# Perceiver block: normalisation and value spreading of the lane attentions on ScalarE, 16-bit integer rounding of weights, new step places

### What does this kernel compute?

```python
x = x + L0_xattn(layernorm(x), ctx)   # causal cross attention, 16 heads of 16: the causal mask leaves 32 keys
x = x + L0_attn(layernorm(x))         # self attention at given offsets, position bias, sigmoid gate
x = x + L0_ffn(layernorm(x))          # quantised: weights to 4 bits in blocks of 32, activations to 16 bits
x = x + L1_xattn(layernorm(x), ctx)   # full cross attention, 257 keys
x = x + L1_attn(layernorm(x))         # causal self attention plus a bias from Pluecker lines
x = x + L1_ffn(layernorm(x))          # gated, hidden width 1024

def lpbq_dequant(w):                  # the weights of L0_ffn
    wb = w.reshape(O, I // 32, 32)
    s = maximum(max(abs(wb), axis=-1, keepdims=True) / 7, 1e-12)
    return (clip(round(wb / s), -8, 7) * s).reshape(O, I)
```

### What was edited?

In all three lane attentions, and in the normalisation of L1_xattn, the normalised tile xn is written by ScalarE as x * rstd + (-mean * rstd) instead of by VectorE; GpSimd makes the extra factor nmr with two more small instructions. The spread values (vbd, 128x1024) of X0 and A0 and of A1 are written by four ScalarE instructions of 128x256 instead of one GpSimd instruction. The weights' quotient is written as int16, which rounds it, and the separate rounding step (adding MAGIC) goes. All steps get new slots.

```diff
 # ScalarE
+            def a_scale(kind, l, n):
+                act.wait_ge(s["nmr_ready"], tile(n, l))
+                af(xn[l], xl[:, n - NORM[kind], l, :], ACT.Identity, scale=rstd[l][:, :], bias=nmr[l][:, :])\
+                    .then_inc(s["xn_ready"], 1)
+            def a_spread_values(kind, l, n):
+                act.wait_ge(s["v_turned"], tile(n, l))
+                to = vbd[l].rearrange("p c (r e) -> p c r e", e=HD)
+                for j in range(J):
+                    r = af(to[:, :, j, :], vq[l].rearrange("p (c e) -> p c e", e=HD), ACT.Identity,
+                           scale=(half4 if kind == A0 else mask4)[:, j:j + 1])
+                r.then_inc(s["v_spread"], 1)
-                attention(X0, [(3, a_xnT), (5, a_keys), (5, a_values), (10, a_exp), (12, a_pT), (16, a_oT)]),
-                attention(A0, [(3, a_xnT), (5, a_keys), (5, a_values), (5, a_gate), (10, a_exp), (12, a_pT)])])
+                attention(X0, [(0, a_scale), (2, a_xnT), (4, a_keys), (7, a_values), (9, a_spread_values),
+                               (10, a_exp), (12, a_pT), (17, a_oT)]),
+                attention(A0, [(1, a_scale), (3, a_xnT), (4, a_keys), (5, a_values), (7, a_gate),
+                               (9, a_spread_values), (10, a_exp), (11, a_pT)])])
+            def c_scale(t):
+                act.wait_ge(s["nmr_ready"], N1 + t + 1)
+                act.wait_ge(s["xnT_ready"], N1 + t)
+                af(c_xn, x[:, t, :], ACT.Identity, scale=c_rstd[:, :], bias=c_nmr[:, :]).then_inc(s["xn_ready"], 1)
...
-                attention(A1, [(3, a_xnT), (4, a_lines), (4, a_values), (14, a_keys), (19, a_exp), (21, a_pT),
-                               (25, a_oT)])])
+                attention(A1, [(3, a_scale), (3, a_xnT), (8, a_lines), (9, a_values), (11, a_spread_values),
+                               (17, a_keys), (22, a_exp), (24, a_pT), (27, a_oT)])])
 # TensorE
-            steps_0 = [(2, p_turn), (4, p_project), (8, p_scores), (11, p_turn_probs), (13, p_values), (15, p_turn_out),
-                       (17, p_out)]
+                attention(X0, "x0", [(2, p_turn), (5, p_project), (10, p_scores), (12, p_turn_probs),
+                                    (14, p_values), (16, p_turn_out), (19, p_out)]),
+                attention(A0, "a0", [(3, p_turn), (5, p_project), (9, p_scores), (11, p_turn_probs), (13, p_values),
+                                    (15, p_turn_out), (18, p_out)])])
-                attention(A1, "a1", [(2, p_turn), (4, p_project), (13, p_slots), (16, p_scores), (20, p_turn_probs),
-                                     (22, p_values), (24, p_turn_out), (26, p_out)])])
+                attention(A1, "a1", [(2, p_turn), (5, p_project), (14, p_slots), (17, p_scores), (20, p_turn_probs),
+                                    (22, p_values), (25, p_turn_out), (27, p_out)])])
 # VectorE
-            def d_scale(kind, l, i, n):
-                dve.wait_ge(s["rstd_ready"], tile(n, l))
-                v.tensor_scalar(xn[l], xl[:, i, l, :], mv[l][:, 0:1], rstd[l][:, :], ALU.subtract, ALU.mult)\
-                    .then_inc(s["xn_ready"], 1)
-                    v.tensor_tensor(w, w, wi.broadcast_to(W_PART), ALU.mult).then_inc(w_divided, 1)
-            def d_w_round(kind, m, i, n):
-                if m < 3:
-                    w, wm, ws, wi = w_part(m, i)
-                    dve.wait_ge(w_divided, 3 * i + m + 1)
-                    v.tensor_scalar(w, w, MAGIC, None, ALU.add).then_inc(w_rounded, 1)
+                    v.tensor_tensor(w_int[m][:, :, :], w, wi.broadcast_to(W_PART), ALU.mult).then_inc(w_rounded, 1)
-                    v.scalar_tensor_tensor(w, w, -MAGIC, ws.broadcast_to(W_PART), ALU.add, ALU.mult)\
-                        .then_inc(wT_quant, 1)
+                    v.tensor_tensor(w, w_int[m][:, :, :], ws.broadcast_to(W_PART), ALU.mult).then_inc(wT_quant, 1)
-                attention(X0, [(0, d_norm), (1, d_scale), (6, d_keys), (6, d_turn_values), (9, d_mask), (9, d_max),
-                               (9, d_shift), (11, d_sums), (14, d_norm_out), (18, d_add)]),
-                attention(A0, [(0, d_norm), (1, d_scale), (6, d_keys), (6, d_turn_values), (9, d_mask),
-                               (9, d_max), (9, d_shift), (11, d_sums), (14, d_norm_out),
-                               (16, d_gate_out), (18, d_add),
-                               (2, d_w_max), (3, d_w_scale), (4, d_w_inverse), (8, d_w_divide), (12, d_w_round),
-                               (15, d_w_multiply), (19, d_f_stats)], enter_a0)])
+                attention(X0, [(0, d_norm), (7, d_keys), (8, d_turn_values), (9, d_mask), (10, d_max),
+                               (11, d_shift), (12, d_sums), (14, d_norm_out), (18, d_add)]),
+                attention(A0, [(0, d_norm), (1, d_w_max), (4, d_w_scale), (6, d_keys), (7, d_w_inverse),
+                               (7, d_turn_values), (8, d_mask), (9, d_max), (10, d_shift), (10, d_w_divide),
+                               (11, d_sums), (12, d_norm_out), (16, d_gate_out), (16, d_w_multiply), (17, d_add),
+                               (19, d_f_stats)], enter_a0)])
-                attention(A1, [(0, d_norm), (1, d_scale), (4, d_slots), (6, d_turn_values), (9, d_lines), (15, d_keys),
-                               (18, d_mask), (18, d_max), (18, d_shift), (20, d_sums), (23, d_norm_out),
-                               (27, d_add)])])
+                attention(A1, [(0, d_norm), (4, d_slots), (8, d_turn_values), (10, d_lines), (16, d_keys),
+                               (18, d_mask), (18, d_max), (18, d_shift), (19, d_sums), (24, d_norm_out),
+                               (27, d_add)])])
 # GpSimd: the same two additions also in c_rsqrt
                 p.tensor_scalar(vare[l][:, :], mv[l][:, 1:2], EPS, None, ALU.add).then_inc(s["vare_ready"], 1)
+                p.tensor_scalar(nmr[l][:, :], mv[l][:, 0:1], -1.0, None, ALU.mult).then_inc(s["vare_ready"], 1)
...
+                p.tensor_tensor(nmr[l][:, :], nmr[l][:, :], rstd[l][:, :], ALU.mult).then_inc(s["nmr_ready"], 1)
-            run_lanes(pool, SLOTS0, [attention(kind, [(0, b_rsqrt), (2, b_bias), (7, b_values)]) for kind in (X0, A0)])
+                attention(X0, [(4, b_rsqrt), (15, b_bias)]),
+                attention(A0, [(0, b_rsqrt), (9, b_bias)])])
-                (0, b_rsqrt), (2, b_bias), (8, lambda kind, l, i: lines(l, i)),
-                (10, b_values), (11, lambda kind, l, i: lines_unit(l, i))])])
+                attention(A1, [(0, b_rsqrt), (8, lambda kind, l, i: lines(l, i)), (8, b_bias),
+                               (14, lambda kind, l, i: lines_unit(l, i))])])
```

More of the change, by code:

```diff
@@ L137, in perceiver @@
         rstd = [sb(f"rstd{l}", [P, 1]) for l in range(NL)]
+        nmr = [sb(f"nmr{l}", [P, 1]) for l in range(NL)]
         nmx = [sb(f"nmx{l}", [P, H]) for l in range(NL)]
@@ L173, in perceiver @@
         W_PART = [P, 48 // NT, 32]
+        w_int = [sb(f"w_int{m}", W_PART, I16) for m in range(3)]
         f_stats4 = f_stats.rearrange("p (i l) c -> p i l c", l=NL)
@@ L199, in perceiver @@
         c_stats, c_mv, c_ve, c_rstd = sb("c_stats", [P, 6]), sb("c_mv", [P, 2]), sb("c_ve", [P, 1]), sb("c_rstd", [P, 1])
+        c_nmr = sb("c_nmr", [P, 1])
         HALF, QUAD = BLK // 2, 4 * BLK
@@ L253, in perceiver @@
         ctxk_in = lanes("ctxk_in")
-        names = ("stats_ready mv_ready vare_ready rstd_ready xn_ready xnT_ready xnT_copied x_biased "
+        names = ("stats_ready mv_ready vare_ready rstd_ready nmr_ready xn_ready xnT_ready xnT_copied x_biased "
                  "qk_ready v_ready k_masked qT_copied v_copied v_turned v_spread scores_ready scores_masked max_ready scores_shifted "
@@ L284, in link @@
             eng.wait_ge(chain, links[chain])
-        w_max, w_scale, w_inverse, w_divided, w_rounded = map(
-            sem, ("w_max", "w_scale", "w_inverse", "w_divided", "w_rounded"))
+        w_max, w_scale, w_inverse, w_rounded = map(sem, ("w_max", "w_scale", "w_inverse", "w_rounded"))
         wT_quant, wT_turned, wT_copied = sem("wT_quant"), sem("wT_turned"), sem("wT_copied")
@@ L600, in attention @@
                          for at, step in steps])
-            steps_0 = [(2, p_turn), (4, p_project), (8, p_scores), (11, p_turn_probs), (13, p_values), (15, p_turn_out),
-                       (17, p_out)]
-            run_lanes(pe, SLOTS0, [attention(X0, "x0", steps_0), attention(A0, "a0", steps_0)])
+            run_lanes(pe, SLOTS0, [
+                attention(X0, "x0", [(2, p_turn), (5, p_project), (10, p_scores), (12, p_turn_probs),
+                                    (14, p_values), (16, p_turn_out), (19, p_out)]),
+                attention(A0, "a0", [(3, p_turn), (5, p_project), (9, p_scores), (11, p_turn_probs), (13, p_values),
+                                    (15, p_turn_out), (18, p_out)])])
             for l in range(NL):
@@ L957, in attention @@
                 return (lambda: None,
```

(41 more changed lines are left out.)

### Where does the old version spend its time?

The page is one execution under the profiler, slowest core; times in us unless marked ns, Lnnn a source line. Parts: engine busy times, 40 slices in busy tenths (PEclk is TensorE's granted clock), DMA queues, the critical chain, the costliest instruction groups (busy, mean ns, idle before and its releaser), DMA issues.

```text
span 1717.7 us, 32453 instructions
## 1 busy us (share of the span) xinstructions
PE 1491.3 (87%) x12556; PEld 1142.5 (67%) x12556; DVE 955.5 (56%) x1988; ACT 601.5 (35%) x1505; POOL 526.6 (31%) x597
## 2 busy tenths in 40 slices
PE   4888877795499999999996677769999999999999
PEld 3766665442387777777774455546886886887787
DVE  3889999548835555565564577744323423422432
ACT  2444343457635555454542222222221221221211
POOL 2444333000014765764542788830000000000000
PEclk9999899898699999999996899979999999999999
DMA  7000000000103133135110000011340341242140
GB/s 266 20 12 2 1 0 1 1 0 0 39 3 140 43 135 140 37 140 202 37 31 1 1 2 0 0 44 40 131 172 13 130 171 55 91 167 98 67 148 13
DMA packets 49499, 111.37 MB, mean 65 GB/s; under 512 B 4240, under 2 KB 6800, under 8 KB 46864
## 3 DMA queue, kind: packets, MB, share of 16 engines
q1 hardware_dynamic: 49424, 110.36, 18.3%
HBM read 99.86 MB, written 10.49 MB: 64 GB/s over the span
## 4 chain that ended last, share of the span: by engine, by line
PE 67%; DVE 18%; issue 5%; POOL 4%; ACT 4%; DMA 1%; SPq 0%; DVEq 0%; POOLq 0%; ACTq 0%
PE ps L824 21%; PE ps L477 12%; PE ps L670 7%; PE ps L676 6%; PE ps L483 4%; PE ps L696 4%; PE ps L875 3%; DVE R L1477 3%; PE ps L648 3%; PE ps L707 2%; DVE amax L1354 2%; POOL lrn L1789 1%; DVE R L1177 1%; DVE nmx L1224 1%; DVE R L1215 1%
## 5 line engine op out<-in xcount | busy, mean ns | idle before, releaser
L824 PE MATMUL ps<-R 128*128 128x256 f32 x1792 | 388.6, 379 | 3.5 <-DVE R L1609 3.5
L824 PEld LDWEIGHTS ps<-R 128*128 128x128 f32 x1792 | 340.0, 190 | 52.3 <-issue 6.5
L477 PE MATMUL ps<-R 128*128 128x128 f32 (+1 forms) x1344 | 312.8, 394 | 6.2 <-DVE R L1350 3.7
L477 PEld LDWEIGHTS ps<-R 128*128 128x128 f32 x1344 | 195.4, 199 | 122.2 <-issue 113.6
L1734 POOL TENSOR_TENSOR R<-R,c_inv 128x1024 f32<-128x1024 f32 x64 | 122.4, 1912 | 196.5 <-DVE c_inv L1514 196.5
L1067 ACT ACTIVATE R<-ps,c_nmx 128x257 f32<-128x257 f32 x256 | 118.1, 474 | 111.8 <-DVE c_nmx L1501 111.8
L1477 DVE COPY R<-ps 128x512 f32<-128x512 f32 x128 | 88.2, 689 | 107.4 <-PE ps L696 106.1
L670 PE MATMUL ps<-R,x_wk 128*128 128x256 f32 x512 | 128.9, 394 | 0.0
L676 PE MATMUL ps<-x_wv,R 128*128 128x256 f32 x512 | 121.1, 379 | 0.0
L1810 POOL TENSOR_SCALAR g_ve<-g_mv 128x4 f32<-128x4 f32 x4 | 0.9, 232 | 346.9 <-DVE g_mv L1571 346.9
L670 PEld LDWEIGHTS ps<-R,x_wk 128*128 128x128 f32 x512 | 92.9, 191 | 17.0 <-issue 0.8
(11 more groups left out here) (194 smaller groups left out, 2432.8 us busy)
## 6 DMA issues: line engine op xcount, KB each, us to landing
R<-quadrant_sums SPq DMA_DIRECT2D x32, 1024.0 KB, 6.9
R<-in_f_hq SPq DMA_DIRECT2D x32, 768.0 KB, 4.6
R<-in_ctxT SPq DMA_DIRECT2D x64, 257.0 KB, 2.7
R<-in_f_hq SPq DMA_DIRECT2D x8, 1024.0 KB, 8.1
quadrant_sums<-R SPq DMA_DIRECT2D x8, 1024.0 KB, 8.1
R<-in_f_w SPq DMA_DIRECT2D x3, 1024.0 KB, 7.3
R<-in_ctxk SPq DMA_DIRECT2D x16, 128.0 KB, 2.1
out<-x SPq DMA_DIRECT2D x4, 512.0 KB, 2.6
```

The source lines that it names most:

```text
L477: r = mm(dst, w[:, ki, fo * P:(fo + 1) * P], src[:, ki, :], start=(ki == 0), stop=(ki == KI - 1))
L824: r = mm(ps[:, 4 * (g % 2) + bk, half * HALF:(half + 1) * HALF], f_wr[g % 3][:, w, ki * P:(ki + 1) * P], src[:, k, ki, :], start=(ki == 0) ...
```

### How long did it take before?

| what | value |
|---|---|
| time, median of 3 runs | 1720.23 us (1719.94 to 1720.95) |
| the profiled execution: its own time | 1719.48 us |
| the profiled execution: span | 1717.7 us |
| mean granted clock of TensorE | 0.956 |
| busy, share of the span: TensorE / VectorE / ScalarE / GpSimd | 87% / 56% / 35% / 31% |
| X0, from 22 to about 155 us | four lanes |
| A0, from about 155 to 308 us | four lanes |
| L0_ffn and L1_xattn, 308 to about 908 us | TensorE busy 234.07 of the 240 us from 620 to 860 us |
| A1, about 941 to 1130 us | four lanes |
| ScalarE, one copy of 128x256 (L902), mean | 384 ns |
| ScalarE, one normalisation of 128x256 in L0_ffn (L975), mean | 588 ns |
| GpSimd's addition of 1 x 128x256 (L1670), mean | 793 ns |

### What was expected?

VectorE was taken to bound A0 and GpSimd to be fullest in A1, with TensorE close behind after the change. The terms summed as 1720 - 22 (A0) - 5 (X0) - 21 (A1) = 1672 us, range 1650 to 1695.

### Faster or slower?

Run time went down by 2.9%.

The changed kernel takes 1669.82 us (median of 4 runs, 1666.77 to 1672.74), against 1720.14 us before; the ratio is 0.9706 with a 95% interval of 0.9689 to 0.9724. That is 50 us less. The profiled execution took 1669.58 us, its span is 1667.8 us.

A forecast was written before the change was run, and what follows sets the result against it.

The forecast's parts named there:

- the stages that were counted at nothing: Outside the three lane stages: TensorE is busy nearly throughout, so no change was expected.
- A0, forecast 22 us less: A0: VectorE bounds; about 29 us of rounding and normalisation leave it, so the stage takes about 22 us less.
- The share of 85 to 90%: A0: two equally full engines do not reach their bound; at 85 to 90% it takes 130 to 138 us.
- A1, forecast 21 us less: A1: GpSimd, the fullest engine, loses 30 us of spreading and gains 7 us; about 21 us less.
- X0, forecast 5 us less: X0: normalisation, about 6 us, leaves VectorE while TensorE keeps its work; half to all counted, 5 us less.
- The sign of that term: X0: taking the normalisation from VectorE was claimed to make the stage shorter, by 5 us.
- the rule by which the stages were sized: Lane stages: time from the fullest engines' busy time at a share below full, giving A0 130 to 138, A1 162 to 170 us.
- a way to the slower side: Lane stages: ScalarE's spreading ahead of exponentials and later slots delay each of 48 tiles; 1745 us, chance of slower 0.06.
- ScalarE was not the bound: Lane stages: ScalarE gains some 37 us a stage, to about 91 in X0 and A0, 85 in A1, nowhere the bound.

### Why the prediction came out right, and where its steps were wrong

The forecast was 1672 us and 1669.82 us were measured. The sum was right, in part by luck: A1 gained 7 us more than was counted, X0 3 us less, and the stages that were counted at nothing took 2 us more. The steps were right only in part, and the cause of the gain was not named.

**The cause.** The 50 us come from the new order of the steps together with the moved work. The moved work and the int16 rounding with all old places took 1718.7 us, no gain; the new places with none of the moved work took 1701.6 us, a gain of 17; both took 1669.8 us. In A1, 28 of the 50 us, neither half gains anything alone (+0.8 and +2.4 us).

**A0, forecast 22 us less, measured 22.2.** The reason given was that VectorE bounds the stage and loses 29 us, 23 of them the rounding step at 1.89 us each. The share of 85 to 90% gave 15 to 23 us less, of which nearly the most was taken. VectorE's busy time over the whole stage did fall, by 34 us, but the step itself was never 1.89 us of work. Put back into the changed kernel it took 354 ns and cost nothing (1667.9 us). Before, it ran beside GpSimd's spreading, started with it and ended with it. Deleting only the step from the kernel before gained 5 us, since the division and the scale met GpSimd's instructions then (1548 and 807 ns in place of 868 and 320). Moving all steps to the new places, with everything else as it was, brought it to 353 ns and took 16 us from A0; how much of this came from parting the two instructions and how much from the rest of the order was not separated. The moved work with the old places took 8.6 us from A0 and left it at 163.3 us, 13.6 above the changed kernel, with the same 126 us of VectorE; of those 13.6, TensorE's own list is worth 5.1, VectorE's 0.1, and the rest, ScalarE's or GpSimd's lists or all lists together, was not separated.

**A1, forecast 21 us less, measured 27.9.** GpSimd was named as the fullest engine, 30 us of spreading were to leave it, and it is one condition: with the spreading back on it GpSimd was 92% busy, a tile took 10.84 us in place of 9.94, and 17 us were lost. It isn't enough. With the copies of lines and values ahead of the exponential on ScalarE, as before the change, 15.6 us are lost. With the normalisation on VectorE 40.5 us are lost, and with VectorE's old order 45.9, more than the whole gain. Where A1's time goes in each of these kernels, by TensorE, whose work is the same (stretches of nearly the whole stage):

| A1 of | us | TensorE idle | TensorE busy | granted clock |
|---|---|---|---|---|
| the kernel before | 233 | 69.7 | 163.3 | 0.87 |
| the changed kernel | 204 | 54.4 | 149.6 | 0.90 |
| it, spreading on GpSimd | 221 | 70.3 | 150.7 | 0.90 |
| it, values ahead of the exponential | 219 | 66.7 | 152.4 | 0.90 |
| it, normalisation on VectorE | 244 | 70.8 | 173.2 | 0.79 |
| it, VectorE's old places | 250 | 71.3 | 178.7 | 0.77 |

The change takes 15 us of TensorE's idle time and 14 us of its busy time out of A1. Undoing any of the four parts brings at least 12 us of the idle time back, and undoing either of the last two also makes the same instructions busy for 24 to 29 us longer, at a lower clock. These losses are each measured with the rest of the change in place and don't add up to the gain.

**X0, forecast 5 us less, measured 1.9.** Taking the normalisation from VectorE was counted as the gain. The sign of that term was wrong: with it back on VectorE, X0 is 3.8 us shorter. The way from the mean and variance to the normalised tile has got longer: an extra product on GpSimd (0.60 us in the mean of X0 and A0), and 0.60 us on ScalarE in place of 0.37 to 0.41 on VectorE where it waits for nothing. X0's gain lies in the places: they alone took 6.2 us from it, and the moved work alone added 5.1.

**The step that failed** is the rule by which the stages were sized: the busy time of the fullest engine divided by 85 to 90%. The same loads took 163 us with all the old places and 149 with the new ones in A0, and 11.53 and 9.94 us a tile in A1. The rule could not tell these orders apart, so its share fitted the new one by chance. The new slots got no term of their own; they entered only as a way to the slower side, which did not happen.

**ScalarE was not the bound,** as forecast: busy 95 of 139 us in A0, with 0.50 us for a spreading instruction and 0.60 for a normalisation where 0.4 to 0.6 was counted. But its order matters, as the exponential shows. L0_ffn and L1_xattn, where nothing was expected, took 2.1 us more in the profiled execution; kernels with the same code there differ by 1.8 us, so a loss is not shown.

### What carries over to other kernels?

A stage of several engines that hand tiles round is sized by its ring of waits. The busy time of the fullest engine decides only where it is near the whole, as GpSimd's was at 92% with A1's spreading on it. So before pricing moved work, lay one beat (the time from one tile to the next) of all engines side by side and ask which instruction would start earlier. Look at minimum and median of a group: an instruction that takes 318 ns once and 2050 ns eleven times is waiting inside, and deleting it can hand the wait to another. Read an order by TensorE's idle time and by its granted clock: about 70 us of idle time in A1 went with 221 us in one order and with 250 us in another.

### What did the runs show of the hardware?

- VectorE's `tensor_scalar` on 128x384 float32, SBUF to SBUF, took 0.35 us alone and 2.05 us when it started 0.13 us after a GpSimd `tensor_tensor` on 128x1024 (1.97 us); it ended 0.21 us after it. When it started 0.15 us ahead of it, it took 0.32 us. Not every VectorE instruction waits: beside that last GpSimd instruction an addition of a PSUM result to 128x256 took 0.41 us and the statistics of 128x256 took 0.43 us, as elsewhere. The Trainium skill (Trainium Architecture — The Big Picture, section "What this means for kernel authors") says that VectorE and GpSimd share a pair of SBUF ports, held as an exclusive lock rather than divided. The trace agrees for this pair: the step ended 0.21 us after the other, so nearly all of its 0.35 us of work waited for the other's end.
- TensorE's granted clock in A1, with the normalisation on VectorE, stood at 0.50 (1.2 of 2.4 GHz) for nearly 6 us, from within the second of two waits of 1.32 and 1.76 us that stood less than a microsecond of work apart; the four 128x512 projections took 3.62 us against 1.88 us at full clock. With VectorE's old order it was 0.54 from 1056 to 1059 us, where one wait of 3.02 us ended at 1057.07. With one wait of 1.88 us a beat, some beats stay at 1.00. The Trainium skill (TensorE: Matmul & The Clock Gate, Part 1) names 1.2 and 2.4 GHz as the two states of the clock gate. The records of all these kernels show only 0.50 and 1.00; shares between them, as 0.86, are then stretches with both.
- Idle time of TensorE alone doesn't tell the clock. With A1's spreading on GpSimd a beat had waits of 0.90, 0.46 and 1.55 us, the last away from the others, and the clock was 0.98 from 940 to 1080 us; with VectorE's old order a beat had one wait of about 3.0 us and the clock was 0.79 from 961 to 1061 us. That the place of the waits makes the difference was not tried by itself.
- With TensorE's work and its order untouched, the normalisation on VectorE made A1 longer by 40 us and VectorE's old order by 46 us. Of these, 16 and 17 us were more idle time of TensorE, and 24 and 29 us were longer busy time of the same instructions at the lower clock.
